# Decoder layer: the high half of the attention output projection issued ahead of the transposes of probabilities

## The edit

The output projection of unit n-1 is split in two. The four matmuls that read `oT_hi` are issued ahead of the transposes of the probabilities of unit n and wait for `oT_hi_ready` alone; the two that read `oT_lo` stay behind the transposes. The accumulation starts and stops at the same matmuls as before, the waits for the weights and for a free accumulator (`z_ready`) go with the first four, and `wo_done` is given by the last two.

```diff
-            def project_output(n):
+            def acc_of(n):
+                s = n % GS
+                return acc[s // 2][:, (s % 2) * DM:(s % 2 + 1) * DM]
+
+            def project_high(n):
 
                 q, s = divmod(n % UNITS, GS)
                 g = n // UNITS
-                pe.wait_ge(S["oT_lo_ready"], n + 1)
+                pe.wait_ge(S["oT_hi_ready"], n + 1)
                 if n == 0:
                     pe.wait_ge(S["wo_ready"], QUADS)
                 if g and q == 0 and s in (0, 2):
                     pe.wait_ge(S["z_ready"], 2 * g - (s == 0))
-                out_ = acc[s // 2][:, (s % 2) * DM:(s % 2 + 1) * DM]
                 k = 0
-                for oT, w in ((oT_hi, wo_hi), (oT_hi, wo_lo), (oT_lo, wo_hi)):
+                for w in (wo_hi, wo_lo):
                     for c in range(OC):
-                        last = pe.matmul(out_, oT[:, c, :], w[q][:, c, :],
-                                         start=(q == 0 and s % 2 == 0 and k == 0),
-                                         stop=(q == QUADS - 1 and k == 3 * OC - 1), skip_group_check=True)
+                        pe.matmul(acc_of(n), oT_hi[:, c, :], w[q][:, c, :],
+                                  start=(q == 0 and s % 2 == 0 and k == 0), stop=False, skip_group_check=True)
                         k += 1
+
+            def project_low(n):
+
+                q = n % UNITS // GS
+                pe.wait_ge(S["oT_lo_ready"], n + 1)
+                for c in range(OC):
+                    last = pe.matmul(acc_of(n), oT_lo[:, c, :], wo_hi[q][:, c, :], start=False,
+                                     stop=(q == QUADS - 1 and c == OC - 1), skip_group_check=True)
                 last.then_inc(S["wo_done"], 1)
...
                 a(n)
+                if 1 <= n <= SLOTS:
+                    project_high(n - 1)
                 if n < SLOTS:
                     transpose_probs(n)
                 if 1 <= n <= SLOTS:
-                    project_output(n - 1)
+                    project_low(n - 1)
                 b(n)
```

## The computation

```python
q = x @ wq                                   # 16 heads of 64
k, v = jnp.split(x @ wkv, 2, axis=-1)
...
sim = jnp.einsum('bwid,bwjd->bwij', qw, kw) * scale
sim = jnp.where(causal, neg, sim)
attn = jax.nn.softmax(sim, axis=-1)
out = jnp.einsum('bwij,bwjd->bwid', attn, vw)
out = out.reshape(b, h, n, dh).transpose(0, 2, 1, 3).reshape(b, n, h * dh)
return out @ wo + bo
```

## The kernel as it stood

| | |
|---|---|
| median of 3 runs | 1193.23 us (1191.01 to 1196.05) |
| the profiled execution | 1192.13 us, span 1190.3 us |
| PE, busy | 1011.9 us, 85% |
| VectorE (DVE), busy | 826.7 us, 69% |
| ScalarE (ACT), busy | 655.8 us, 55% |
| GpSimd (POOL), busy | 499.0 us, 42% |
| L1680, transposes of probabilities on PE | 512 instructions, 80.8 us busy, idle before 29.0 us |
| L1696, output projection with `oT_hi` | 512 instructions, 94.5 us busy |
| L1708, weighing of the values | 1024 instructions, 85.3 us busy, idle before 12.8 us |

### One profiled run, no edit

The page is one execution under the profiler, slowest core; times in us unless marked ns, Lnnn a source line. Parts: engine busy times, 40 slices in busy tenths (PEclk is TensorE's granted clock), DMA queues, the critical chain, the costliest instruction groups (busy, mean ns, idle before and its releaser), DMA issues. The chain is left out here.

```text
span 1190.3 us, 24166 instructions
## 1 busy us (share of the span) xinstructions
PE 1011.9 (85%) x7400; PEld 830.3 (70%) x7400; DVE 826.7 (69%) x3267; ACT 655.8 (55%) x2251; POOL 499.0 (42%) x638
## 2 busy tenths in 40 slices
PE   5999998999899899999999988746787777798870
PEld 3788877787678787777877777635576656687660
DVE  7667668668667777877876876864475737468772
ACT  2666675676576676577667677523443333344542
POOL 6300102514332540550451445355558746556762
PEclk9999999999999999999999999857998979899985
DMA  6001001111110420211111022312223123226663
GB/s 194 12 19 37 21 10 55 45 55 25 41 54 20 54 76 16 56 44 54 51 33 45 11 67 76 99 38 63 67 73 70 55 72 72 64 80 219 201 190 128
DMA packets 74275, 79.19 MB, mean 67 GB/s; under 512 B 23772, under 2 KB 62849, under 8 KB 74154
## 3 DMA queue, kind: packets, MB, share of 16 engines
q1 hardware_dynamic: 64458, 57.06, 16.8%
q0 software_dynamic: 9696, 20.61, 6.1%
HBM read 58.62 MB, written 19.02 MB: 65 GB/s over the span
## 5 line engine op out<-in xcount | busy, mean ns | idle before, releaser
L1644 PE MATMUL proj_bank<-wx 128*128 128x512 f32 x768 | 213.5, 413 | 15.0 <-ACT big L845 10.9
L859 ACT ACTIVATE big<-big,neg_max 128x128 f32<-128x128 f32 x512 | 198.5, 391 | 30.0 <-DVE neg_max L1126 29.0
L1644 PEld LDWEIGHTS proj_bank<-wx 128*128 128x128 f32 x768 | 135.4, 189 | 54.7 <-ACT big L845 14.9
L838 ACT ACTIVATE big<-proj_bank 128x512 f32<-128x512 f32 x128 | 76.3, 596 | 147.2 <-PE proj_bank L1644 146.1
L1146 DVE COPY big<-prob_bank 128x512 f32<-128x512 f32 x128 | 88.0, 688 | 54.0 <-PE prob_bank L1680 49.6
L699 POOL TENSOR_SCALAR_AFFINE_SELECT early<-early 128x512 f32<-128x512 f32 x32 | 21.2, 664 | 244.7 <-ACT early L895 244.6
L773 POOL DMA_INDIRECT pair_out<-big,output_of x78 | 82.1, 1052 | 92.8 <-ACT big L1009 84.6
L1122 DVE CUSTOM_DVE_ANT_0 big<-score_bank,mask 128x128 f32<-128x128 f32 x512 | 117.6, 284 | 1.2 <-issue 0.9
L1656 PE MATMUL proj_bank<-wx 128*128 128x256 f32 x726 | 112.1, 290 | 2.8 <-ACT big L838 2.8
L991 ACT ACTIVATE eT_hi<-score_bank 128x256 fp32r<-128x256 f32 x78 | 29.9, 383 | 144.5 <-PE score_bank L1870 144.2
L1680 PE MATMUL prob_bank<-ident,big 128*128 128x128 f32 x512 | 80.8, 281 | 29.0 <-DVE oT_lo L1082 27.3
(11 more groups left out here) (280 smaller groups left out, 2366.2 us busy)
## 6 DMA issues: line engine op xcount, KB each, us to landing
early<-maxima SPq DMA_DIRECT2D x32, 256.0 KB
early<-pair_out SPq DMA_DIRECT2D x16, 512.0 KB, 6.4
big<-in_x_dram SPq DMA_DIRECT2D x8, 512.0 KB
x_res<-in_x_dram SPq DMA_DIRECT2D x8, 512.0 KB, 3.6
x_res<-in_ctx_dram SPq DMA_DIRECT2D x8, 512.0 KB, 3.7
early<-in_ctx_dram SPq DMA_DIRECT2D x32, 128.0 KB, 2.8
y_rows<-early SPq DMA_DIRECT2D x8, 512.0 KB, 3.4
early<-y_rows SPq DMA_DIRECT2D x8, 512.0 KB, 5.3
```

The lines of the kernel that those rows point to most:

```text
L859: act.activation(probs[:, k, h, :], probs[:, k, h, :], ACT.Exp, bias=neg_max[:, k, h:h + 1], scale=ATT_SCALE, accum_out=row_sum[:, k, h:h ...
L1644: last = pe.matmul(proj_bank[:], w[q][:, c, col:col + P], xT_[:, c, :], start=(k == 0), stop=(k == 3 * KC - 1))
```

## On the chip

The changed kernel takes 1199.84 us (median of 14 runs, 1196.71 to 1202.93) against 1191.62 us for the kernel before in the same comparison. The profiled execution took 1200.1 us. TensorE's mean granted clock was 0.935 in it and 0.936 in the trace before, so the clock does not tell the two kernels apart.

The account below looks back on a forecast made before the run. TensorE was taken to set the pace in most of the 128 attention slots, with only its idle time fillable. 1193.2 us minus 6 us gained plus 3 us lost gave 1190 us, within 1181 to 1198.

Parts of the forecast that it names:

- in a slot without a wait nothing is lost: Attention slots: transposes and VectorE's copy come 0.5 us later, but the copy's 0.64 us slack before the weighing absorbs it.
- 9.5 us of filled waits: TensorE's 27 waits before the transposes of probabilities: the four high matmuls fill 0.35 us of each on average.
- 6 us of them: Gain left from the filled waits, after part returns at the weighing where VectorE's copy is late: about 6 us.
- The slots without a projection of values: One slot per group and the last four lack the slack: about 12 lose up to 0.4 us; 3 us taken.
- The way to slower that was named: VectorE's other work delays the copy, 40 slots lose 0.25 us, filled waits return: about 1200 us; slower had chance 0.11.

## Review

### Why the prediction was wrong

The forecast was 1190 us, a little faster, within 1181 to 1198 us. Measured was 1199.84 us against 1191.62 us, slower by 0.56% (0.40 to 0.72%).

**The main cause.** The four high matmuls push the end of the transposes of probabilities back by 0.47 us, and with it VectorE's copy of them. VectorE works in the order of its program, and behind that copy stand pieces of the mLSTM layer on which GpSimd and TensorE wait. The slots come in groups of 16, and in slots 0 and 4 of a group this chain sets the pace, from the third group on. With TensorE's order untouched and only the release of the copy given 0.5 us later, in all slots, the kernel took 1.0091 times as long as before (1.0056 to 1.0125); with the late release in slots 0 and 4 alone 1.0035 times (1.0015 to 1.0055). With the changed kernel, but the old order in slots 0 and 4, the loss was gone: 0.9999 (0.9979 to 1.0019).

**What failed: the slack was taken at one reader alone.** The prediction said that in a slot without a wait nothing is lost, because the copy ends 0.64 us ahead of the weighing of the values, the matmuls that read it, and comes only 0.5 us later. For an ordinary slot this was true: it took 4.69 us before and 4.68 us after, and the slack shrank to 0.15 us. But it was extended to slots with a piece of the mLSTM layer. In slot 4 the weighing starts 1.38 us after the copy's end, both before and after the change, and still the slot lost 0.53 us: the head output that VectorE computes behind the copy came later, TensorE's transposes of the next inputs waited 0.58 us for it, and the weighing stood behind them. This wait is new and stands in the trace six times, once in each of the last six groups. In slot 0 the delay went from the copy through VectorE's residual and moments, GpSimd's mask and its normalization of the head outputs, and VectorE's statistics of these to the copy of slot 2, with 14.95 us from the first copy to the weighing of slot 2 in both traces. A sign was there before the change: VectorE waited 49.1 us in 71 slots for exactly these transposes. In each of them it had nothing else to do, so a later end delays the work behind it until a wait for something else takes that up; after the change the idle time was 89.1 us.

**The gain held, the cost did not.** The prediction took 9.5 us of filled waits and left 6 us of them. The waits ahead of the transposes did fall, from 27.3 to 17.7 us, by 9.6 us; the waits ahead of the weighing rose by 10.3 us, from 11.9 to 22.2 us. What each is worth is read from one group that the traces repeat well (slots 96 to 111). There the late release alone costs 1.91 us and the changed kernel loses 0.84 us, so the rest of the change pays back 1.07 us. The first two groups lose nothing in either kernel, if one slot that no two traces repeat is left aside. If the other six all went like this one, that would be a gain of 1.07 x 6 = 6.4 us against a cost of 1.91 x 6 = 11.5 us; the forecast was 6 us against 3 us. The cost is the term that was mis-sized, by nearly four times. The estimate of the cost agrees with the whole time of the kernel with the late release, 0.91% or 10.8 us. The difference, a loss of 5.0 us, lies in the measured 0.40 to 0.72% (4.8 to 8.6 us). The attention slots of the one pair of traces grew by 5.75 us; that is no check of it, as 3.4 us of growth and 2.1 us of shrinking lie in slots that do not repeat.

**The slots without a projection of values.** The prediction named them as the only loss, 3 us in some 12 slots that lose up to 0.4 us each (12 x 0.4 is 4.8 us, and not the 4 us that it gave as the most). Slot 11 of a group is such a slot. It lost 0.47 to 0.49 us in all eight groups, 3.9 us in sum, and slot 12 gave the same back right behind it. With the old order in slots 0, 4 and 11 the kernel took 0.9977 times as long as before (0.9953 to 1.000). Slot 12 kept its gain there in the five groups 2 to 6, and the group of slots 96 to 111 was 0.70 us shorter than before, instead of 0.22 us with slots 0 and 4 alone. In time the two can't be told apart.

**The way to slower that was named** gave about 1200 us, close to what was measured, but the size is luck: its terms, 40 slots at 0.25 us and nothing gained, add up to 1203 us. Its mechanism was that VectorE's other work delays the copy until the weighing waits for it, and that the filled waits return there. In slot 2 of a group this is what is seen: the copy stands behind VectorE's statistics, and the wait ahead of the weighing grew from 0.91 to 1.36 us. But it was not found in 40 slots, and what brought the loss in slots 0 and 4 ran the other way round: the copy delayed the other work. A loss with only the weighing waiting for a late copy would have left the late release in slots 0 and 4 at 1.000.

**What stays open.** Steps of 0.03 to 0.05 us in six slots of the group, 0.24 us in sum and about 1.4 us over six groups, come with the new order of TensorE's work and not with the late release. They may lie in the changes between the kinds of matmul that follow each other; no run isolated that. The steps before the first slot and behind the last, 2 us of the 7.8 us between the two profiled spans, were not looked into.

### What to carry to other kernels

Work moved ahead of a step fills that step's idle time where there is some, and delays that step's release where there is none. Price the delay at everything that stands behind the consumer in its own queue, not at the one reader in view; a consumer that sits idle for this release in many places is a sign that the delay may go through. The Trainium skill ("Perfetto Trace Analysis", Optimization Strategy) says to find the gaps of the engine and to make what they wait for start sooner or end faster. Here the gaps were filled instead, 9.6 us of them, and the total got longer. The fault was one order for all slots: with the old order in two slots of sixteen the loss was gone.

### What the runs showed beyond that

- Most slots repeat from trace to trace within some hundredths of a microsecond, and in the middle groups from group to group too, while the whole time moves by several microseconds from run to run (1186.04 to 1197.02 us for one kernel on one chip). A single trace of each kernel therefore shows a step of 0.05 us in a slot, which the whole times here do not resolve.
- A few slots do not repeat: slot 48 took 8.79 us before, 10.76 us in the changed kernel and 5.86 us with the late release in all slots. In the first two traces VectorE's copy is idle for 4.3 and 5.8 us there on a release that the profile gives only as remote; in the others it is 2.1 to 2.9 us, and none with the late release in all slots. What holds it was not looked into. Such slots have to be kept out of a comparison of single traces, and a sum over all slots hides them.
- A sum over a fixed window of time can cut off a slot when the kernel gets longer. Here the window up to 790 us left out a wait of 5.9 us of the changed kernel, so that the filled waits looked like 15.5 us instead of 9.6 us.
